# Causal attention: the inputs of two tiles turned and split at every second step

## The diff under test

At even steps TensorE turns the tiles i and i+1, four matmuls in a row, into a PSUM region of two tiles; ScalarE copies both with one instruction of 128x256, and VectorE subtracts both with one of 128x256. At odd steps none of the three is there. x_hi and x_lo become double buffers of pairs. The counts of the semaphores follow. The turn keeps its place in the order of each engine.

```diff
-    x_hi, x_lo = sb("c_x_hi", [P, 2, P], F32R), sb("c_x_lo", [P, 2, P], F32R)
+    x_hi, x_lo = sb("c_x_hi", [P, 2, 2, P], F32R), sb("c_x_lo", [P, 2, 2, P], F32R)
...
-    ps_y, ps_xT = ps["O"][:, 0:D], ps["O"][:, D:2 * D]
+    ps_y, ps_xT = ps["O"][:, 0:D], ps["O"][:, D:3 * D].rearrange("p (k x) -> p k x", k=2)
...
-            if live(i, 0, N):
+            if i % 2 == 0 and live(i, 0, N):
                 if layer == 0:
                     if i == 0:
                         pe.wait_ge(m["gates"], GROUPS)
-                    pe.wait_ge(m["y"], i + 1)
+                    pe.wait_ge(m["y"], i + 2)
                 else:
                     pe.wait_ge(f["res"], i // GT + 1)
-                wait(pe, s_xlo, base + i)
+                wait(pe, s_xlo, pairs + i // 2)
                 wait(pe, s_res, base + max(i - 4, 0))
-                pe.matmul(ps_xT[0:D // 2, :], Y[:, i, 0:D // 2], c("ident"), start=True, stop=True)
-                pe.matmul(ps_xT[D // 2:D, :], Y[:, i, D // 2:D], c("shift"), start=True,
-                          stop=True).then_inc(s_xturned, 1)
+                for k in range(2):
+                    pe.matmul(ps_xT[0:D // 2, k, :], Y[:, i + k, 0:D // 2], c("ident"), start=True, stop=True)
+                    mm = pe.matmul(ps_xT[D // 2:D, k, :], Y[:, i + k, D // 2:D], c("shift"), start=True, stop=True)
+                mm.then_inc(s_xturned, 1)
...
-            if live(i, 0, N):
-                act.wait_ge(s_xturned, base + i + 1)
-                wait(act, s_qkv, 3 * (base + i - 1))
-                act.activation(x_hi[:, i % 2, :], ps_xT, ACT.Copy).then_inc(s_xhi, 1)
+            if i % 2 == 0 and live(i, 0, N):
+                act.wait_ge(s_xturned, (base + i) // 2 + 1)
+                wait(act, s_qkv, 3 * (base + i - 2))
+                act.activation(x_hi[:, i // 2 % 2], ps_xT, ACT.Copy).then_inc(s_xhi, 1)
...
-            if live(i, 0, N):
-                dve.wait_ge(s_xhi, base + i + 1)
-                dve.tensor_tensor(x_lo[:, i % 2, :], ps_xT, x_hi[:, i % 2, :].bitcast(F32),
+            if i % 2 == 0 and live(i, 0, N):
+                dve.wait_ge(s_xhi, (base + i) // 2 + 1)
+                dve.tensor_tensor(x_lo[:, i // 2 % 2], ps_xT, x_hi[:, i // 2 % 2].bitcast(F32),
                                   ALU.subtract).then_inc(s_xlo, 1)
```

More of the change, by code:

```diff
@@ L1057, in project @@
             cols = slice(n * INNER, (n + 1) * INNER)
-            pe.matmul(out, x_hi[:, g % 2, :], w_hi[:, cols], start=True, stop=False)
-            pe.matmul(out, x_hi[:, g % 2, :], w_lo[:, cols], start=False, stop=False)
-            pe.matmul(out, x_lo[:, g % 2, :], w_hi[:, cols], start=False, stop=True).then_inc(s_qkv, 1)
+            pe.matmul(out, x_hi[:, g // 2 % 2, g % 2, :], w_hi[:, cols], start=True, stop=False)
+            pe.matmul(out, x_hi[:, g // 2 % 2, g % 2, :], w_lo[:, cols], start=False, stop=False)
+            pe.matmul(out, x_lo[:, g // 2 % 2, g % 2, :], w_hi[:, cols], start=False, stop=True).then_inc(s_qkv, 1)
         def step(layer, i):
-            base = layer * N
+            base, pairs = layer * N, layer * N // 2
             if live(i, 1, N):
@@ L1073, in step @@
                         pe.wait_ge(f["gelu"], len(HCH) * GROUPS)
-                pe.wait_ge(s_xlo, base + i)
+                pe.wait_ge(s_xlo, pairs + (i + 1) // 2)
                 project(layer, i, 0)
@@ L1080, in step @@
                 pe.wait_ge(s_oT, 2 * (G + 1))
-                pe.wait_ge(s_xlo, base + min(i, N))
+                pe.wait_ge(s_xlo, pairs + min((i + 1) // 2, N // 2))
                 wait(pe, s_res, G)
```

## What the kernel has to compute

```
x = x + window_attention(layernorm(x))            # not touched
x = x + mlstm(layernorm(x), ctx, ctx)             # not touched
n = layernorm(x)
for l in range(2):                                # DEPTH
    h = shift_token(n)                            # second half of the features from the token before
    q, k, v = split(h @ wqkv[l])                  # 128 -> 3 * 512, 8 heads of 64
    q, k = rotary(l2norm(q) * qs, l2norm(k) * ks)
    n = n + local_attention(q, k, v) @ wo[l]      # causal, sequences of 64 tokens
    n = n + gated_ffn(shift_token(n))
x = x + n
```

## The kernel as it stood

| what | value |
|---|---|
| median of 3 runs (lowest to highest) | 804.71 us (801.75 to 806.59) |
| the profiled execution | 801.98 us, span 800.2 us |
| busy share of the span | PE 91%, DVE 83%, POOL 69%, ACT 63% |
| 590 to 620 us (steady causal steps), busy of 30 us | PE 30.00, DVE 27.80, POOL 26.39, ACT 22.76; granted clock 1.00 |
| x_hi, L1203, ACT, 128x128 | 276 ns mean, 64 in the kernel |
| x_lo, L1264, DVE, 128x128 | 279 ns mean, 64 in the kernel |
| res, L1251, DVE, 128x128; rcos, L1237, DVE, 128x512 | 281 ns; 685 ns |
| oT, L1222, ACT, 128x256 | 382 ns |

### Its profile

The page is one execution under the profiler, slowest core; times in us unless marked ns, Lnnn a source line. Parts: engine busy times, 40 slices in busy tenths (PEclk is TensorE's granted clock), DMA queues, the critical chain, the costliest instruction groups (busy, mean ns, idle before and its releaser), DMA issues.

```text
span 800.2 us, 23868 instructions
## 1 busy us (share of the span) xinstructions
PE 731.8 (91%) x8896; PEld 558.3 (70%) x8896; DVE 666.2 (83%) x1480; ACT 505.4 (63%) x1196; POOL 550.1 (69%) x587
## 2 busy tenths in 40 slices
PE   4899878887789999999997999899999999979996
PEld 1355457666467878888876788677888888757885
DVE  3798758997698999999994897899999999967894
ACT  4655236887467777777774443677777777754432
POOL 3588754433587888888882464698888888864450
PEclk9999865555899999999997999999999999996999
DMA  9200001221000000000000000000000000000101
GB/s 307 52 1 1 0 1 41 55 41 60 1 1 3 2 2 2 3 2 3 2 3 1 1 1 2 1 3 2 3 2 4 2 3 2 2 2 1 41 27 40
DMA packets 27841, 14.53 MB, mean 18 GB/s; under 512 B 17792, under 2 KB 25088, under 8 KB 27728
## 3 DMA queue, kind: packets, MB, share of 16 engines
q1 hardware_dynamic: 27056, 12.25, 5.7%
q10 hardware_dynamic: 672, 0.75, 0.3%
HBM read 10.90 MB, written 2.10 MB: 16 GB/s over the span
## 4 chain that ended last, share of the span: by engine, by line
POOL 33%; PE 31%; issue 23%; DVE 7%; ACT 4%; POOLq 1%; DMA 0%; DVEq 0%; ACTq 0%
POOL c_rot L1322 12%; POOL c_rsum L1332 11%; POOL c_pnorm L1313 8%; PE ps L1425 5%; PE ps L236 3%; PE ps L1400 3%; PE ps L1402 3%; PE ps L1401 3%; PE ps L278 2%; PE ps L633 2%; POOL c_ssc L1307 2%; PE ps L246 2%; PE ps L657 1%; PE ps L292 1%; PE ps L1434 1%
## 5 line engine op out<-in xcount | busy, mean ns | idle before, releaser
L1332 POOL TENSOR_TENSOR c_rsum<-c_rcos,c_rsin 128x512 f32<-128x512 f32 x128 | 161.2, 1280 | 15.5 <-DVE c_rsin L1238 15.5
L1322 POOL TENSOR_TENSOR c_rot<-c_rsum,c_inv 128x512 f32<-128x512 f32 x128 | 130.8, 1043 | 11.3 <-ACT c_inv L1192 7.8
L1237 DVE TENSOR_TENSOR c_rcos<-ps,c_costab 128x512 f32<-128x512 f32 x128 | 87.7, 685 | 30.0 <-ACT c_sq L1167 29.9
L1313 POOL TENSOR_TENSOR c_pnorm<-c_prob,c_sinv 128x512 f32<-128x512 f32 x64 | 66.7, 1043 | 38.8 <-DVE c_sinv L1277 38.8
L1167 ACT ACTIVATE c_sq<-ps 128x512 f32<-128x512 f32 x128 | 75.5, 590 | 26.3 <-PE ps L1060 24.2
L1058 PE MATMUL ps<-wqkv_hi,c_x_hi 128*128 128x512 f32 x192 | 87.9, 458 | 2.5 <-ACT b_decay L764 1.4
L1238 DVE TENSOR_TENSOR c_rsin<-ps,c_sintab 128x512 f32<-128x512 f32 x128 | 86.9, 679 | 0.0
L1173 ACT ACTIVATE c_qkT<-ps 128x512 f32<-128x512 f32 x128 | 76.2, 595 | 3.2 <-PE ps L1144 3.1
L1269 DVE TENSOR_REDUCE c_ss<-c_sq 128x16 f32<-128x1024 f32 x64 | 77.2, 1207 | 0.0
L1059 PE MATMUL ps<-wqkv_lo,c_x_hi 128*128 128x512 f32 x192 | 76.7, 400 | 0.0
L1084 PEld LDWEIGHTS ps<-lwo,c_oT 128*128 128x128 f32 x512 | 69.6, 200 | 9.7 <-ACT c_oT L1222 4.8
(11 more groups left out here) (189 smaller groups left out, 1872.7 us busy)
## 6 DMA issues: line engine op xcount, KB each, us to landing
b_ctxT<-in_ctxT SPq DMA_DIRECT2D x8, 256.0 KB, 3.5
ctxpad<-in_ctx SPq DMA_DIRECT2D x32, 64.0 KB, 3.0
out<-Y SPq DMA_DIRECT2D x8, 256.0 KB, 2.2
wqkv<-in_wqkv SPq DMA_DIRECT2D x2, 768.0 KB, 7.3
w<-in_w SPq DMA_DIRECT2D x2, 341.0 KB, 5.1
X<-in_x SPq DMA_DIRECT2D x2, 256.0 KB, 4.4
X<-in_x SPq DMA_DIRECT2D x1, 512.0 KB, 7.3
lwo<-in_lwo SPq DMA_DIRECT2D x2, 256.0 KB, 5.3
```

The lines of the kernel that those rows point to most:

```text
L1237: dve.tensor_tensor(rcos[:, heads], qk[:, heads], costab[:, heads], ALU.mult).then_inc(s_rcos, 1)
L1313: pool.tensor_tensor(pnorm[:], prob[:, g % 2], sinv[:].unsqueeze(2).broadcast_to([P, LH, SEQ]), ALU.mult).then_inc(s_pn, 1)
L1322: pool.tensor_tensor(rot[:, heads], rsum[:, heads], inv[:, heads].unsqueeze(2).broadcast_to([P, LH, LHD]), ALU.mult).then_inc(s_rot, 1)
L1332: pool.tensor_tensor(rsum[:, heads], rcos[:, heads], rsin[:, heads], ALU.add).then_inc(s_rsum, 1)
```

## Forecast, written ahead of the run

Two loops closing at the product with v were taken to bound the step: 6.82 us even, 6.47 odd. A pair loses 0.21 us, some 30 pairs 6 us, on 804.71 us: forecast 810 us, range 803 to 814.

## On the chip

The kernel needs nearly the same time, 0.38% more.

The changed kernel takes 806.7 us (median of 20 runs, 805.86 to 809.04); the kernel before took 803.52 us in its 20 runs (801.47 to 807.62). The ratio is 1.0038, with a 95% interval of 1.0026 to 1.0051: 0.38% slower, some 3.2 us. The forecast was 810 us, 5.3 us above the 804.71 us known before the change and 6.5 us above the 803.52 us of the 20 runs. The direction was right and the time lies inside the stated range, but the loss is only half to six tenths of the forecast one.

A forecast was written before the change was run, and what follows sets the result against it.

The forecast's parts named there:

- Main cause of the measured loss: At even steps, a second pair of matmuls on TensorE lengthens the loop through pT, from 6.54 to 6.82 us.
- Copies in pairs: Merged x_lo on VectorE (0.42 us against 2 x 0.28) and x_hi on ScalarE (0.38) save instructions but not path.
- The turn left out at odd steps: At odd steps up to 0.37 us could come back, but VectorE's loop stops the step at 6.47, a gain of 0.07.
- Two loops: Both close at the product with v: TensorE's order through pT sets 6.54 us, VectorE's is 0.07 us shorter.
- VectorE's loop: From rcos through subtraction, product with v, next projection and square to rcos: 6.47 us, 0.07 us below the step.
- The size of the second turn: A second pair of matmuls on TensorE at even steps costs between 0.20 and 0.37 us, taken as 0.28.
- The number of pairs, and what is given back: In the causal phase some 30 undisturbed pairs lose 6 us, a few tenths less where phases overlap.
- The way to a faster kernel: VectorE's loop has more slack, or slack carries over: pair gains 0.37 - 0.28 or 0.14 us, about 801 us; faster 0.16.

## Afterwards

### Why the prediction was right about the direction and too high in size

**Main cause of the measured loss (right).** The change transposes ("turns") the inputs of two tiles at every even step and of none at odd ones. Steps that nothing else disturbs are called steady. At even steps TensorE now turns two tiles ahead of the transposes of the probabilities, so ScalarE's copy of these (pT) and the product with v, which ends the step, come later. Even steps take 6.71 us instead of 6.53. With nothing but a second turn added to the kernel before at even steps, the two steady stretches took 165.60 and 172.35 us; in the changed kernel they take 165.61 and 172.33, in the kernel before 163.35 and 170.06. With one turn per step and the copies still in pairs they went back to 163.56 and 170.08.

**Copies in pairs are off the path of a steady step (right).** The prediction said that the merged x_hi and x_lo (ScalarE's rounded copy of the turned tile and VectorE's subtraction) only move idle time. They took 0.38 us (two of 0.28 before) and 0.41 us (two of 0.28), VectorE's work of a pair fell by 0.15 us, and its idle time at the end of odd steps grew to 0.57 us. The run with the turns alone put back shows that neither costs nor gives anything in a steady step. At the start of layer 1 they are worth some 0.2 us (32.51 to 32.30 us in that run).

**The turn left out at odd steps gives little (right), but it gives nothing, not 0.07 us (wrong).** Two loops close at the product with v: one through TensorE's own order and pT, one through VectorE's subtraction of the maximum. The prediction held pT for the one that released the product before the change, by 0.07 us. It took 0.05 us from VectorE's end to TensorE's start, from another wait, in the FFN. From the subtraction to the product it takes 0.12 us, in the kernel before (588.76 to 588.88) as in the changed one (587.70 to 587.82). So VectorE's loop already set the step, and the other loop was some 0.04 us shorter, by the 0.22 us that the second turn costs less the 0.18 that reach the step. With the odd turn cut to 8 columns in the kernel before, pT was ready 0.33 us ahead and the steady stretches still took 163.57 and 170.08 us. TensorE's matmul row had shown 163.35 busy us in a stretch of 163.35, yet taking work from it changed nothing. The Trainium skill, Perfetto Trace Analysis, section Identifying the Most-Contended Engine, says that matmul busy time is not a good measure of how close TensorE is to its limit, because pipelined instructions look smaller in the trace. The runs here agree that it is no such measure, though here the row reads full.

**The size of the second turn (sized too high).** The prediction took 0.28 us for the second pair of matmuls, between 0.20 and 0.37. It is 0.22: the turn of one tile takes 0.37 us to the next load and that of two 0.59, each with one gap of 0.17 us before this load. A turn is two matmuls, one for each half of the features, and their loads and matmuls start within 0.01 us of each other in the trace. This agrees with the Trainium skill, TensorEngine Tiling (Array Packing), Key Properties: different tiles of the array can load and multiply in parallel. Of the 0.22 us, 0.18 reach the step. That the loss of a pair came out near the forecast, 0.18 us against 0.28 - 0.07 = 0.21, is luck: one error raised it and the other lowered it.

**The number of pairs, and what is given back (the step that failed).** The prediction multiplied 0.21 us by some 30 pairs and took off a few tenths for phases that overlap, which is 6 us. Only 25 pairs are steady: 25 x 0.18 = 4.5 us, and the trace has 4.53. The part given back was also sized too low. Where the causal phase of layer 1 starts beside the last groups of the FFN, the turn left out is on the path, and these steps gain 0.73 us (32.51 to 31.78), 0.52 of it by the turn itself; the first steps of layer 0 took 0.19 us less, which is within what they vary. That leaves 4.53 - 0.73 - 0.19 = 3.61 us in the two traces and 3.18 us between the medians (interval 2.1 to 4.1), not the 5.3 us between the forecast of 810 us and the 804.71 us it started from. With the second turn added and none left out, the start of layer 1 gained next to nothing (32.46 us) and the kernel took 809.34 us.

**The way to a faster kernel** that the prediction named was that VectorE's loop has more slack than 0.07 us, or that slack of one step would be used in the next. The loop has none, as the run with the short odd turn shows, and slack isn't carried over: both loops close at the same product, so the step takes the longer of the two each time. The steady pairs of the changed kernel alternate between 6.53 and 6.71 us, and an odd step doesn't pay back what an even one lost.

**Open.** One turn per step with the copies in pairs keeps the steady steps at their old length, and its causal phases took 406.97 us against 407.24. But its kernel time lay between 801.18 and 808.37 us, and the runs don't tell whether it equals that of the kernel before. Its profiled execution was longer in stages of other phases. Why the first rcos of layer 1 starts 0.33 us later with the copies in pairs is open too.

### What to carry to other kernels

Merging small operations of a pipeline into every second step made one step longer here and the other no shorter: where two loops close at the same instruction with nearly no slack between them, the longer step is paid in full and the shorter one is not refunded. Before moving work in time, ask for each step which loop closes last, and take the delay between two engines at that very wait, not at another. Count the steady steps, and look at the first and last steps of a phase by themselves, where other things bound the time and the sign can turn. When steps are compared between two traces, check that the mark they start from hasn't moved itself.

### What the runs showed that was not expected

- The same kind of wait, TensorE on VectorE, shows 0.05 us from the end of the one to the start of the other at the FFN's projection (454.26 to 454.31) and 0.11 to 0.12 us at the product with v.
- With the residual add of 0.28 us taken out of VectorE's loop at odd steps of the changed kernel, the odd step fell only from 6.53 to about 6.47 us: the second rcos then starts 0.10 us after ScalarE's second square, so this square is the next limit, 0.06 us behind the first.
- Stretches outside the causal phase differ between executions by about as much as the effect of this change: the FFN of layer 0 took 89.21 us at a granted clock of 0.98 and 92.35 at 0.91, the ends of the six profiles. A steady causal step repeats within 0.02 us, but for single ones (6.71 us instead of 6.53 once in the kernel before).
